# A graph network of four layers on one core: ScalarE issues the node tiles' stores, and SyncE and GpSimd run on past a stage's end

**Profile.** The page is one execution under the profiler, slowest core; times in us unless marked ns, Lnnn a source line. Parts: engine busy times, 40 slices in busy tenths (PEclk is TensorE's granted clock), DMA queues, the critical chain, the costliest instruction groups (busy, mean ns, idle before and its releaser), DMA issues.

```text
span 9043.0 us, 133634 instructions
## 1 busy us (share of the span) xinstructions
PE 6180.8 (68%) x22573; PEld 3676.4 (41%) x22573; DVE 6089.9 (67%) x19656; ACT 3946.9 (44%) x13326; POOL 5257.9 (58%) x5176
## 2 busy tenths in 40 slices
PE   0000035558778859556888884999999988888888
PEld 0000022234444445344655554544444464544545
DVE  8637723447777743344777774599999976777777
ACT  1000012224444412223444542388888826666665
POOL 6776156665555545666555554477777615555553
PEclk9999997779988865677999997699999999999999
DMA  8110012222222212222222221222222212222221
GB/s 284 28 31 20 11 33 60 56 57 61 60 60 60 59 35 57 55 56 55 59 59 61 61 60 32 80 74 74 73 74 74 67 39 61 60 62 61 60 60 54
DMA packets 657800, 552.65 MB, mean 61 GB/s; under 512 B 338684, under 2 KB 581910, under 8 KB 657638
## 3 DMA queue, kind: packets, MB, share of 16 engines
q0 software_dynamic: 219392, 333.74, 14.0%
q1 hardware_dynamic: 423398, 203.40, 8.3%
q10 hardware_dynamic: 14976, 15.18, 0.6%
HBM read 428.92 MB, written 119.74 MB: 61 GB/s over the span
## 4 chain that ended last, share of the span: by engine, by line
DVE 32%; PE 32%; issue 15%; another core or an unknown queue 13%; DVEq 4%; ACT 3%; PEldq 1%; DMA 0%; POOL 0%; PEld 0%; ACTq 0%; SPq 0%; POOLq 0%
PE bank L1114 13%; PE bank L1104 4%; DVE arena L1494 4%; DVE arena L1487 4%; PE bank L1036 3%; DVE arena L1475 3%; PE bank L1101 3%; DVE arena L1515 2%; DVE arena L1485 2%; DVE arena L1496 2%; PE bank L1083 2%; DVE arena L1507 2%; PE bank L1086 1%; DVE arena L1493 1%
## 5 line engine op out<-in xcount | busy, mean ns | idle before, releaser
L714 POOL DMA_INDIRECT arena<-node_table,arena x3528 | 3616.2, 1025 | 2463.2 <-issue 1428.9
L1114 PE MATMUL bank<-arena 128*128 128x384 f32 (+2 forms) x7040 | 3060.4, 561 | 908.6 <-DVE arena L1507 733.7
L915 ACT ACTIVATE arena<-arena 128x64 f32<-128x64 f32 x6174 | 1668.3, 338 | 1399.2 <-DVE arena L1485 924.9
L1114 PEld LDWEIGHTS bank<-arena 128*128 128x128 f32 x7040 | 1349.8, 205 | 2240.4 <-issue 1383.0
L1515 DVE TENSOR_TENSOR arena<-arena,bank 128x384 f32 (+2 forms) x1760 | 1009.6, 574 | 684.7 <-remote 413.5
L1485 DVE TENSOR_TENSOR arena<-bank,arena 128x128 f32<-128x128 f32 x1764 | 505.0, 286 | 1092.6 <-remote 487.0
L1104 PE MATMUL bank<-arena 128*128 128x384 f32 (+1 forms) x2646 | 1220.4, 544 | 0.0
L633 POOL DMA_INDIRECT rows_by_dst<-arena x780 | 796.8, 1022 | 539.1 <-issue 292.7
L658 POOL DMA_INDIRECT rows_by_src<-arena x782 | 783.4, 1002 | 400.3 <-issue 269.5
L902 ACT ACTIVATE arena<-arena 128x160 f32<-128x160 f32 x2646 | 969.1, 414 | 8.4 <-DMA arena<-node_table,arena 8.4
L1501 DVE TENSOR_TENSOR arena<-arena 128x256 f32<-128x256 f32 x1764 | 731.4, 415 | 0.0
(11 more groups left out here) (172 smaller groups left out, 7844.7 us busy)
## 6 DMA issues: line engine op xcount, KB each, us to landing
arena<-node_table,arena POOLq DMA_INDIRECT x3528
arena<-rows_by_dst SPq DMA_DIRECT2D x666, 80.0 KB
arena<-rows_by_src SPq DMA_DIRECT2D x222, 142.0 KB
rows_by_src<-arena SPq DMA_DIRECT2D x31, 994.0 KB
arena<-in_edge_attr_dram SPq DMA_DIRECT2D x195, 128.0 KB
rows_by_dst<-arena SPq DMA_DIRECT2D x17, 1020.0 KB, 17.0
node_table<-arena SPq DMA_DIRECT2D x196, 80.0 KB
rows_by_dst<-arena POOLq DMA_INDIRECT x782
```

What stands on the lines that cost most here:

```text
L714: pool.indirect_dma_start(out=b["gath"][s][:, g, :], out_offset=None, in_=table, in_offset=bass.IndirectOffsetOnAxis(ap=b["rows"][q].bitca ...
L915: ins = act.activation(b["X"][s][:, g, v:v + 64], b["X"][s][:, g, c["xw"] - 64:c["xw"]], ACT.Copy, scale=b["rows"][q][:, 2 * (n % 2) + g, ...
L1114: ins = pe.matmul(bank[:, 4 + 2 * s, 0:c["aw"]], Sx[:, g, :], X[:, g, 0:c["aw"]], start=g == 0, stop=g == 1)
```

**Timings so far.**

| | before |
|---|---|
| time, median of 3 runs | 9037.94 us |
| the profiled execution | 9044.82 us, its span 9043.0 us |
| mean granted TensorE clock | 0.888 |
| TensorE, VectorE, ScalarE, GpSimd busy | 68%, 67%, 44%, 58% |

**Computes.**

```python
h = jnp.maximum(_layernorm(x, axis=-1), 0.0)
f0, f1 = x0 @ Wl1_0, einsum('num,uv->nvm', x1, Wl1_1)         # node tiles: the table
w = silu(edge_scalars @ Wfc1) @ Wfc2                          # edges
e0, e1 = f0[edge_src], f1[edge_src]                           # gather from the table
mid = products of w, e0, e1 and the edge attributes
n = segment_sum(mid, edge_dst)                                # sum by node
x = x + sc + alpha * (n @ Wl2)                                # node tiles: the result
```

**Modification.** ScalarE issues the stores of stage 2 in layers L == 1, 2 and 3, each one step behind its own work on the tiles. SyncE and GpSimd split the stage's end in two: they report it, do their rounds of payloads and sends, and only then wait for the other engines. The "pre" rounds thereby move from within stage 2 to ahead of the wait that begins it; in these layers SyncE has no stores left. The number of rounds stays.

```diff
@@ -294,10 +294,18 @@
         block = ctx.enter_context(nc.Block())
         ENGINES = 5
 
+        def ended(e):
+
+            e.drain().then_inc(stage_end, 1)
+
+        def all_ended(e, n):
+
+            e.wait_ge(stage_end, ENGINES * n)
+
         def stage(e, n):
 
-            e.drain().then_inc(stage_end, 1)
-            e.wait_ge(stage_end, ENGINES * n)
+            ended(e)
+            all_ended(e, n)
 
         def front(e):
 
@@ -502,9 +510,11 @@
                     load_payload(r, s)
 
             def load_rounds(first, n):
-                if n:
-                    with sp.Fori(first, first + n) as r:
-                        load_round(r)
+                whole = n - 1 if first + n == ROUNDS else n
+                with sp.Fori(first, first + whole) as r:
+                    load_round(r)
+                for r in range(first + whole, first + n):
+                    load_round(r)
 
             for L, c in enumerate(LAYERS):
                 b = B[L]
@@ -513,47 +523,26 @@
                 with nc.allow_non_contiguous_dma(reason="weights"):
                     for dst, srcw in weight_loads(L):
                         sp.dma_start(dst, srcw).then_inc(weights_in, 16)
-                if L in (1, 2):
-                    load_rounds(first_round(L - 1, "gap") + 1, IN_GAP[L - 1])
                 sp.wait_ge(weights_in, loads_to[L])
                 if L == 0:
                     front(sp)
                 else:
-                    stage(sp, stage_of(L, 1))
-
-
-                def store(t, s, k):
-                    sp.wait_ge(u_ready, k + 2)
-                    sp.dma_start(table[bass.ds(t * P, P), :], b["u"][s][:, 0:D]).then_inc(table_out[s], 16)
-                    if L == 2:
-                        sp.dma_start(skip_dram[bass.ds(t * P, P), :], b["u"][s][:, 160:352]).then_inc(table_out[s], 16)
-
-                def stores(first, n):
-                    with sp.Fori(first // 2, (first + n) // 2) as i:
+                    ended(sp)
+                    if L in (1, 2):
+
+                        load_rounds(first_round(L - 1, "gap") + 1, IN_GAP[L - 1] + IN_PRE[L - 1] - (0 if L == 1 else 1))
+                    all_ended(sp, stage_of(L, 1))
+
+
+                if L == 0:
+                    def store(t, s):
+                        sp.wait_ge(u_ready, t + 3)
+                        sp.dma_start(table[bass.ds(t * P, P), :], b["u"][s][:, 0:D]).then_inc(table_out[s], 16)
+
+                    with sp.Fori(0, NT // 2) as i:
                         for s in range(2):
-                            store(i * 2 + s, s, i * 2 + (NT * L + s + 1))
-
-                if L in (1, 2):
-
-                    n, r0 = IN_PRE[L - 1], first_round(L, "pre")
-                    per = NT // n // 2
-                    def stores_and_round(k, r):
-                        for j in range(per):
-                            for s in range(2):
-                                store(k * (2 * per) + (2 * j + s), s, k * (2 * per) + (NT * L + 2 * j + s + 1))
-                            if r is not None:
-                                for s in range(RING * j // per, RING * (j + 1) // per):
-                                    load_payload(r, s)
-
-                    with sp.Fori(0, n - 2) as k:
-                        stores_and_round(k, k + r0 + 1)
-                    stores_and_round(n - 2, r0 + n - 1)
-                    stores_and_round(n - 1, r0 + n if L == 1 else None)
-                    if 2 * per * n < NT - 1:
-                        stores(2 * per * n, (NT - 1) - 2 * per * n)
-                else:
-                    stores(0, NT - 1)
-                store(NT - 1, 0, NT * L + NT)
+                            store(i * 2 + s, s)
+                    store(NT - 1, 0)
                 for s in range(2):
                     sp.wait_ge(table_out[s], out_count(L + 1, s))
                 if L == 0:
@@ -589,11 +578,10 @@
                     load(QUADS + s, s, (PAIRS + 1) * L + 2 * (QUADS + s) + 2)
                 if L < 2:
                     load_round(first_round(L, "post"))
-                stage(sp, stage_of(L, 3))
-
-
+                ended(sp)
                 if L < 2:
                     load_rounds(first_round(L, "post") + 1, IN_POST[L])
+                all_ended(sp, stage_of(L, 3))
                 if L == 2:
                     def fetch(t, s, k):
                         if k is not None:
@@ -690,13 +678,13 @@
                         pool.wait_ge(scattered[s], 16 * CC * (CHUNKS // 2))
                     pool.wait_ge(rest_scattered, 32)
                 else:
+                    ended(pool)
                     if L < 3:
                         send_rounds(first_round(L - 1, "gap"), IN_GAP[L - 1])
-                    stage(pool, stage_of(L, 1))
+                        send_rounds(first_round(L, "pre"), IN_PRE[L - 1])
+                    all_ended(pool, stage_of(L, 1))
                     if L == 3:
                         pool.memset(b["agg"], 0.0)
-                    if L < 3:
-                        send_rounds(first_round(L, "pre"), IN_PRE[L - 1])
                     if L == 2:
                         for s in range(RING):
                             pool.wait_ge(sent[s], 16 * HC * ROUNDS - (16 * (HC - 2) if s == RING - 1 else 0))
@@ -730,9 +718,10 @@
                 with pool.Fori(moving, ITERS) as i:
                     gather_iteration(i, None)
                 gather(0, 0, 0, 16 * (rows_base(L, 0) + ITERS + 1), (PAIRS + 1) * L + PAIRS + 1)
-                stage(pool, stage_of(L, 3))
+                ended(pool)
                 if L < 2:
                     send_rounds(first_round(L, "post"), IN_POST[L])
+                all_ended(pool, stage_of(L, 3))
                 if L == 2:
 
                     def take(t, s, k):
@@ -849,17 +838,32 @@
                     fill_and_norm(CHUNKS // 2 - 1, False)
                     normed(NT - 1, 0, NT)
                 else:
+                    def store(t, s):
+
+                        act.wait_ge(u_ready, t + (NB + 3))
+                        act.dma_start(table[bass.ds(t * P, P), :], b["u"][s][:, 0:D]).then_inc(table_out[s], 16)
+                        if L == 2:
+                            act.dma_start(skip_dram[bass.ds(t * P, P), :], b["u"][s][:, 160:352]).then_inc(table_out[s], 16)
+
                     normed(0, 0, NB + 1)
                     normed(1, 1, NB + 2)
-                    with act.Fori(0, NT // 2 - 1) as i:
+                    for t in range(2):
+                        normed(t + 2, t, NB + t + 3)
+                        if L == 1:
+                            second(t, t, NB + t + 1)
+                    store(0, 0)
+                    with act.Fori(1, NT // 2 - 1) as i:
                         for s in range(2):
                             normed(i * 2 + (s + 2), s, i * 2 + (NB + s + 3))
                             if L == 1:
                                 second(i * 2 + s, s, i * 2 + (NB + s + 1))
+                            store(i * 2 + (s - 1), 1 - s)
                     normed(NT - 1, 0, NB + NT)
-                if L == 1:
                     for t in range(NT - 3, NT):
-                        second(t, t % 2, NB + t + 1)
+                        if L == 1:
+                            second(t, t % 2, NB + t + 1)
+                        store(t - 1, (t - 1) % 2)
+                    store(NT - 1, 0)
                 stage(act, stage_of(L, 2))
 
 
```

**Predicted.** The prediction took TensorE at its lower clock to bound the node stages, and sends to bound the stage behind the edges. 9038 + 30 + 20 - 25, rounded up for the clock, gave 9065 us, range 8930 to 9150.

**After the run.** Slower: a run takes 1.9% more time than it did.

The changed kernel takes 9218.74 us (median of 8 runs, 9199.98 to 9228.06); beside it the kernel before took 9043.67 us (8 runs, 9031.06 to 9059.46). The ratio is 1.0191, with a 95% interval of 1.018 to 1.0202: 175 us or 1.9% slower. The profiled execution has a span of 9201.0 us, 158 us more than before.

The account below looks back on a forecast made before the run.

Parts of the forecast that it names:

- The node stage is set by TensorE at its lower clock, not by the sends: Node stage of L == 1: TensorE busy 24.56 of 25 us at clock 0.50, 4.60 us per tile; sends hidden under it.
- Unhindered sends stall the engines: Where sends go unhindered, ScalarE waits 13 us at the node stage's start and 33 us in the stage behind the edges.
- Some 8 us per tile while the sends last: Node stage of L == 1: an estimated 8 us per tile until 3535 us, so some 23 tiles done by then.
- my worse case: Node stages with slowed tiles: L == 1 ends near 3655 us, 60 us lost; for L == 2 the upper end is 45.
- If the clock comes back up, nothing is lost: Node stage of L == 1: after the sends, tiles take half the time each and end near 3595 us, nothing lost.
- two cases of which one did not occur: Node stage of L == 1: 60 us lost at 4.6 us per tile, or nothing if the clock rises; 30 us taken.
- Transfers queue behind 16 sends in flight, and only two u buffers are there: Reason given for the waits of ScalarE and TensorE (25 us) where sends go unhindered, at the node stage and behind the edges.
- 12 us gained behind the edges, twice: Behind the edges: GpSimd sat 13.56 us before sends that bound that stage; starting earlier gains some 12 us twice, 25 us.
- +30 +20 -25 us: Forecast changes: 30 us lost in L == 1's node stage, 20 us in L == 2's, 25 us gained behind the edges.

Follow-up runs that it names:

- the run with slow sends: The changed kernel, with GpSimd zeroing 300 columns of an idle buffer and draining after each send of the pre rounds: 9230.46 us, ratio 1.0183.

**Why the prediction had the direction and missed the size.**

The measured outcome is 1.9% slower, and the main cause is that the sends of GpSimd, once nothing ties them to the node tiles, go out in unbroken runs at one per 1.27 us, and that during such runs the signals with which TensorE tells ScalarE and VectorE that a tile is done come up to 49 us late, so that all three stand idle for 15 to 33 us at a time. The direction was only the likelier one, at a chance of 0.47 against 0.37 for faster. With SyncE's payload loads paced by the tiles again, and all else of the change kept, the kernel took 9044.56 us against 9062.74 for the kernel before; with the rounds merely moved back behind the wait but left unpaced it took 9218.39 us; and on another chip, with GpSimd made to drain after every fourth send the stalls were gone and the ratio to the kernel before was 0.9955.

- **"The node stage is set by TensorE at its lower clock, not by the sends": right.** With faster sends the stage did not end sooner. The 144 sends of L == 1 ended at about 3523 us (forecast 3535, before 3575), and the last tile came at 3697 us (before 3594).
- **"Unhindered sends stall the engines": right as a fact,** and read from the right rows: waits of 13 us at the start of the node stage and of 33 us behind the edges, in the kernel before.
- **"Some 8 us per tile while the sends last": this term was mis-sized, and it is the step that failed.** Only 11 tiles were done when the sends ended, not 23: some 16 us per tile. The other 38 at 4.6 us are 175 us, 3522 + 175 = 3697 us, just what was measured. The stage lost 110 us where even my worse case had 60; L == 2 lost 59 us (4 tiles beside the sends, the rest at 2.9 us) where it had 45. The kernel before had waits of 24.5 and 33.2 us, one behind the other, in the stage behind the edges, beside a run of 48 sends; I took a milder pace than those rows show.
- **"If the clock comes back up, nothing is lost": it did not.** From 3550 to 3675 us TensorE was 25.00 of 25 us busy in each window and the granted clock stayed at 0.50. In L == 3, and in the run with slow sends, whose tiles never stalled, such loops ran at 1.00. I had averaged two cases of which one did not occur. The Trainium skill, page "TensorE: Matmul & The Clock Gate", part 1, has two levels of this clock, 1.2 and 2.4 GHz; the windows of whole loops here read 0.50 or 1.00, which agrees.
- **"Transfers queue behind 16 sends in flight, and only two u buffers are there": wrong mechanism.** What came late was TensorE's signals and not a transfer. ScalarE's part of the first tile began 24 us after the end of the matmuls that it needs, that of the second 49 us after, and each time within 0.03 us of the rise of TensorE's semaphore. VectorE wrote every one of the 49 `u` tiles of L == 1 within 0.1 to 0.8 us of ScalarE's part, so the store of two tiles before was not what it waited for. Signals from ScalarE to VectorE, and from both to TensorE, came within a microsecond in the same stalls. With at most eight sends in flight, a limit that seldom held GpSimd back, the stalls were as long (26.95 us), and with the loads of edge values cut to one row in 128 as well. The Trainium skill, page "DMA: Bandwidth & Descriptors", section "Queues, rings and completion order", says that each DMA engine takes turns between its queues packet by packet. No run here measures these turns; by them another queue's transfer would not have to wait for all that stands in GpSimd's, which fits with the stores' being no limit.
- **"12 us gained behind the edges, twice": too high.** GpSimd's first send came 4.6 instead of 13.6 us after its last gather, but the stretch from the last edges to the next statistics shrank by 10.5 us in L == 0 and 2.7 us in L == 1. The sends' end does not bound that stage, as the forecast had it: in the kernel before the last one of L == 0 went out at 3246 us and the statistics began at 3315. The split end alone gave a ratio of 0.9982 (0.9966 to 0.9998).

By its terms the forecast was +30 +20 -25 us; the profile has +110, +59 and about -11. What stays open is why TensorE's signals come late during a run of sends, and whether its matmuls end late or only the signal does, since the profile models their ends. Drains with a pause of about 2.5 us after every four sends cured it. Loading of instructions was a candidate. The Trainium skill, page "Runtime: NRT & Kernel Launch", section "Instruction fetch mechanics", says that each engine refills its instruction store by DMA and that a branch to a page that isn't there waits for one. The trace after speaks against it for ScalarE, which was ready and started 0.03 us after the signal rose, and it has one instruction packet, at 3346 us, in the stalled stretch of L == 1, for some 180 us of stalls.

**What to carry to other kernels.**

A background stream that is freed from the foreground's pace can cost more than it gains, even on engines that share no buffer with it: before untying it, look in the trace for a place where it already runs free, and take the foreground's pace from there, not from where it is held back. If it must run free, break up its runs: a drain of GpSimd after every fourth indirect DMA turned 1.9% slower into 0.45% faster, each against the kernel before on the same chip. When engines wait and the profile names no releaser, lay the end of the producer's instruction beside the start of the consumer's: here that told one engine's late signals from three halted engines. And when an experiment's time says nothing, read the stage: the kernel with slow sends took 9230 us, as long as the bad one, while its tiles ran 2.5 us apart instead of 4.6.

**What the runs showed of the hardware.**

- Beside indirect scatters of GpSimd at 1.27 us each, in unbroken runs of some 30 and more, TensorE's semaphores rise up to 49 us after the recorded end of its matmuls, and ScalarE, VectorE and TensorE stand idle for 15 to 33 us at a time, at a DMA share of only 0.20 to 0.24. ScalarE's and VectorE's own signals are not late. With a drain after each scatter (3.1 us each) or after every fourth, TensorE's come within 2 us.
- A drain of GpSimd between indirect DMAs costs: 1.27 us per send became 3.1 to 3.2 us with a drain after each, 1.8 us on average with one after every fourth.
- From 3550 to 3675 us, after the stalls, TensorE was 25.00 of 25 us busy in each window and its granted clock stayed at 0.50; the same loop kept 1.00 from 3350 to 3450 us in the run with slow sends, where it had not stalled.
